# A macaron block on one core: attention weighings in four blocks a group instead of eight

## The diff under test

The weighings of a group are merged into four blocks. A block that ends in a unit off the diagonal takes the plain lag instead of the block lag. Tiles of probabilities are given out by `place_probs`: full units (512 or 384 wide) go round the ring of four, the units of 256 and 128 have a tile each. Room for these comes from the rings of the output projection, which have seven buffers instead of eight; the load of its piece 13 is issued later.

```diff
@@ class Plan
+    LATE = NKV // 2
...
+        self.place_probs()
...
             if last > block[0]:
-                at = sum(exps[:self.filled[last] + 1]) / sum(exps) + block_lag
+                at = sum(exps[:self.filled[last] + 1]) / sum(exps)
+                at += block_lag if self.units[last][1] == P * self.units[last][0] else plain_lag
...
     def blocks(self, g):
 
-        return [[0], [1, 2, 3], [4], [5], [6], [7], [8], [9, 10, 11]]
+        return [[0, 1, 2, 3], [4, 5], [6, 7], [8, 9, 10, 11]]
...
+    def place_probs(self):
+
+        self.tile, self.weighed, last = {}, {}, {}
+        for g in range(NKV):
+            full = 0
+            for u, (_, _, w) in enumerate(self.units):
+                if w > 2 * P:
+                    tile = full % self.PROBS + (self.PROBS if g >= self.LATE else 0)
+                    full += 1
+                else:
+                    tile = 2 * self.PROBS + (w == P)
+                self.tile[g, u], self.weighed[g, u] = tile, last.get(tile, 0)
+                last[tile] = len(self.units) * g + u + 1
@@ attention_to_end
-    RING = 8
+    RING = 7
...
+        probs += [place(f"short_probs{n}", [P, HPG, w], F32, at) for n, (w, at) in enumerate(((2 * P, 68 * KB),
+                                                                                                (P, 20 * KB)))]
...
         def probs_tile(g, u):
 
-            return probs[u % PROBS + (PROBS if g >= LATE else 0)]
+            return probs[plan.tile[g, u]]
...
-            for n in range(9, 14):
+            for n in range(9, 13):
                 load_piece(n)
             store_last()
             store_recip(NKV - 1)
+            load_piece(13)
...
-                        if hh == 0:
-                            act.wait_ge(probs_free, NU * g + u + 1)
+                        if hh == 0 and plan.weighed[g, u]:
+                            act.wait_ge(probs_free, PROBS + plan.weighed[g, u])
```

More of the change, by code:

```diff
@@ L1428, in attention_to_end @@
         o_res = [place("o_res0", [P, TILES, E], F32, 120 * KB), place("o_res1", [P, TILES, E], F32, 52 * KB)]
[L1429 to L1432, removed]
+        r_ring = ring("recip_sb", F32, (30, 32, 34, 36, 26, 28, 24))
+        c_ring = ring("ctx_sb", F32, (128, 130, 132, 134, 44, 46, 42))
+        c_cut = ring("ctxT_low", F32R, (128, 130, 132, 134, 44, 46, 42))
+        c_top = ring("ctxT_high", F32R, (12, 14, 16, 18, 48, 50, 8))
         down_w = [place("ffn2_down" + part, [P, FC, E], F32R, at) for part, at in (("H", 0), ("L", DOWN))]
@@ L1610, in _ @@
                         load_piece(n)
-            for n in range(4, RING):
+            for n in range(4, RING + 1):
                 load_piece(n)
```

## The program it belongs to

```python
scores = einsum('bhgtd,bhkd->bhgtk', qg, k) / sqrt(DH)      # 4 query heads per key head
scores = where(causal, scores, finfo(float32).min)
attn = softmax(scores, axis=-1)
ctx = einsum('bhgtk,bhkd->bhgtd', attn, v)
```

## Baseline

| what | before |
|---|---|
| median of 3 runs (range) | 1364.58 us (1363.79 to 1364.72) |
| the profiled execution | 1364.53 us, its span 1362.5 us |
| TensorE, share of the span | 97% |
| VectorE, ScalarE, GpSimd | 55%, 38%, 21% |
| granted clock of TensorE | 0.997 |
| 500 to 600 us: TensorE, VectorE, ScalarE busy | 94.10, 85.70, 64.78 us |
| one group in the middle (the turning of the maxima, L870, at 759.07 and again at 784.92) | 25.85 us |
| TensorE's waits for VectorE at the row-max products (L826), 480 to 960 us | 4.2 us |

### Its profile

The page is one execution under the profiler, slowest core; times in us unless marked ns, Lnnn a source line. Parts: engine busy times, 40 slices in busy tenths (PEclk is TensorE's granted clock), DMA queues, the critical chain, the costliest instruction groups (busy, mean ns, idle before and its releaser), DMA issues.

```text
span 1362.5 us, 19574 instructions
## 1 busy us (share of the span) xinstructions
PE 1325.2 (97%) x7017; PEld 877.2 (64%) x7017; DVE 748.1 (55%) x1954; ACT 519.2 (38%) x992; POOL 286.8 (21%) x315
## 2 busy tenths in 40 slices
PE   4899999999999999999999999999999999999999
PEld 3788888888887653333333333334778888788886
DVE  5443534445345778888899999983722222222212
ACT  3322222222212126677777777776211111112111
POOL 1111133134114111333322112112011111111111
PEclk9899999999999999999999999999999999999999
DMA  5212104064012510443234443436560010200100
GB/s 180 94 38 73 63 12 132 22 259 142 2 49 66 117 38 6 71 73 58 52 55 67 85 125 55 67 104 209 196 242 0 31 62 1 93 1 0 62 1 31
DMA packets 95648, 103.28 MB, mean 76 GB/s; under 512 B 50640, under 2 KB 58832, under 8 KB 94784
## 3 DMA queue, kind: packets, MB, share of 16 engines
q1 hardware_dynamic: 92112, 101.68, 27.6%
q10 hardware_dynamic: 3440, 0.36, 0.2%
HBM read 67.08 MB, written 34.41 MB: 74 GB/s over the span
## 4 chain that ended last, share of the span: by engine, by line
PE 90%; DVE 6%; issue 3%; ACT 1%; ACTq 1%; POOLq 0%; DVEq 0%; POOL 0%
PE psum L1858 18%; PE psum L1203 17%; PE psum L1179 9%; PE psum L1832 9%; PE psum L1742 9%; PE psum L1721 8%; PE psum L826 8%; PE psum L463 4%; PE psum L1456 3%; PE psum L340 2%; DVE masked_scores L847 1%; DVE rowmax L841 1%; PE psum L475 1%; PE psum L254 1%; PE psum L244 1%
## 5 line engine op out<-in xcount | busy, mean ns | idle before, releaser
L1891 ACT ACTIVATE probs<-psum 128x512 f32<-128x512 f32 (+1 forms) x608 | 304.7, 584 | 86.1 <-PE psum L1721 83.1
L847 DVE CUSTOM_DVE_ANT_0 masked_scores<-psum,mask 128x128 bf16<-128x128 f32 (+3 forms) x512 | 232.0, 484 | 39.1 <-PE psum L826 35.6
L826 PE MATMUL psum<-k_stack,q_stack 96*128 96x512 bf16 (+3 forms) x768 | 227.8, 328 | 6.6 <-DVE rowmax L847 3.1
L1721 PE MATMUL psum<-q_stack,k_stack 98*128 98x512 bf16 (+1 forms) x608 | 219.6, 371 | 0.3 <-ACT probs L1891 0.3
L841 DVE TENSOR_REDUCE rowmax<-psum 128x1 f32<-128x512 f32 x256 | 175.8, 687 | 5.5 <-PE psum L826 4.6
L1742 PE MATMUL psum<-probs,v_ones 128*32 128x512 f32 (+3 forms) x1536 | 150.6, 494 | 0.4 <-POOL probs L1675 0.4
L1675 POOL TENSOR_SCALAR_AFFINE_SELECT probs<-probs 128x512 f32<-128x512 f32 x128 | 82.0, 641 | 311.9 <-ACT probs L1891 311.9
L2064 DVE SCALAR_TENSOR_TENSOR ffn_hid<-ffn_hid,psum 128x512 f32<-128x512 f32 (+1 forms) x44 | 30.2, 687 | 188.5 <-ACT ffn_hid L1925 188.5
L826 PEld LDWEIGHTS psum<-k_stack,q_stack 96*128 96x128 bf16 x768 | 72.2, 98 | 92.4 <-issue 18.6
L1721 PEld LDWEIGHTS psum<-q_stack,k_stack 98*128 98x128 bf16 x608 | 57.0, 97 | 114.8 <-ACT probs L1891 81.3
L1681 POOL TENSOR_TENSOR ffn_hidL<-ffn_hid,ffn_hidH 128x512 fp32r<-128x512 f32 (+1 forms) x44 | 56.9, 1293 | 337.0 <-ACT ffn_hidH L1931 337.0
(11 more groups left out here) (157 smaller groups left out, 2571.8 us busy)
## 6 DMA issues: line engine op xcount, KB each, us to landing
q_stack<-q_parts SPq DMA_DIRECT2D x90, 128.0 KB, 4.4
q_parts<-parts SPq DMA_DIRECT2D x48, 128.0 KB, 1.8
ffn_x<-L_attn_x SPq DMA_DIRECT2D x4, 1024.0 KB, 6.0
ffn_res<-L_attn_x SPq DMA_DIRECT2D x4, 1024.0 KB, 8.2
x<-ffn_res SPq DMA_DIRECT2D x16, 256.0 KB, 2.1
context<-ctx_out SPq DMA_DIRECT2D x64, 64.0 KB, 2.7
o_res<-x SPq DMA_DIRECT2D x4, 1024.0 KB, 7.0
ctx_sb<-context SPq DMA_DIRECT2D x16, 256.0 KB, 6.7
```

The lines of the kernel that those rows point to most:

```text
L826: self.nc.tensor.matmul(self.psum[:, bank, self.columns(n)], self.q[g % SLOTS][0:SROWS, hh, P * qt:P * qt + P], self.k[g % SLOTS][0:SROWS, ...
L847: self.nc.vector.tensor_tensor_reduce(out=self.unused[:, n % plan.SRING, 0:keys], in0=scores, in1=self.mask[:, BANK - keys:BANK], scale=1. ...
L1721: nc.tensor.matmul(st_tile(g, n), k[slot][0:MROWS, P * kt:P * kt + P], q[slot][0:MROWS, hh:hh + together, q0:q0 + w], start=True, stop=Tru ...
L1891: nc.scalar.activation(probs_tile(g, u)[:, hh:hh + together, 0:units[u][2]], st_tile(g, a), ACT.Exp, scale=DH ** -0.5).then_inc(st_free, 1)
```

## Measured

Change in run time: +0.62%.

The changed kernel takes 1373.4 us (median of 4 runs, 1370.44 to 1373.89) against 1364.59 us before: a ratio of 1.0062, with a 95% interval of 1.0049 to 1.0076. It is slower by 8.8 us. The profiled execution has a span of 1371.9 us, against 1362.5 us.

The account below looks back on a forecast made before the run. The prediction took TensorE to bound attention: of 13.4 us saved (1351.1 us), 2.8 us would stay in groups 6 to 13 and 6.7 us in the others, 9.5 us in all, giving 1355 us, range 1350 to 1362 us.

Parts of the forecast that it names:

- four blocks fewer save 0.84 us a group: Attention on TensorE: 0.21 us a block apart from its columns, eight blocks becoming four; 13.4 us over 16 groups.
- about 0.35 us a group stays: Groups 6 to 13: VectorE runs dry at long blocks, TensorE waits for banks; about 0.35 us each kept, 2.8 us.
- The forecast group of 25.5 us: Groups 6 to 13, lasting 25.85 us before, were each to keep about 0.35 us of the saving.
- a gain of 2.8 us: What groups 6 to 13 together were to keep, at about 0.35 us each.
- its four banks to hold 2.5 us of work: At VectorE: four banks of scores hold some 2.5 us of row maxima, against long blocks of 2.4 us.
- the sum: Gains kept: 2.8 us in groups 6 to 13 and 6.7 us in the other groups, 9.5 us in all.
- keep all 0.84 us, 6.7 us with the last two groups: Groups 0 to 5 (more TensorE work) and the last two (fewer row maxima) keep the whole saving, 6.7 us.
- The shorter ring and the new tiles cost nothing: Output pieces' shorter ring and probability tiles: no cost, since each tile's earlier reader is weighed well before.
- The strongest way to slower: VectorE stands 0.8 us at each of four blocks; eight groups take 27.3 us, 11.6 us lost; 1369 us; slower 0.08.
- a group of 25.0 us: Groups 6 to 13 shortened from 25.85 us by the full saving, leaving VectorE 0.9 us of idle time.

## Looking back

### Why the prediction was wrong

The main cause of the slowdown: longer blocks of weighings keep scores from the two engines behind TensorE, VectorE and ScalarE, and these then hold TensorE back between the blocks for longer than the blocks save. In the eight groups of the middle VectorE has 24.0 us of work a group and stands without scores for 2.28 us instead of 1.86 us; work and standing together are the group, 26.25 us instead of 25.85 us. In groups 2 to 5 it is ScalarE's exponentials that made the group longer, 29.72 us instead of 29.17 us; taken of half the columns they let it fall to 29.11 us. With the old eight blocks put back in the changed kernel it took 1367.19 us instead of 1373.4 us, so the blocks cost about 6 us of the 8.8 us. A load issued later costs most of the rest: moved alone in the old kernel it made it slower by a ratio of 1.0017, some 2.3 us.

- *A block costs 0.21 us on TensorE beside its columns, so four blocks fewer save 0.84 us a group.* Right. Measured on the blocks themselves it is 0.92 us (9.60 to 8.68 us a group). With VectorE and ScalarE both given less work, a group of the middle fell to between 24.74 and 25.16 us, against 25.79 us with eight blocks and VectorE given less work. The Trainium skill, page "TensorEngine Tiling (Array Packing)", Key Properties, says that a change of tiling mode drains TensorE; the weighings, four products side by side on 32 columns each, stand between products on all columns, and the 0.21 us is what the trace shows at such a change.
- *In the eight groups of the middle VectorE takes part of it back, and about 0.35 us a group stays.* The mechanism was right; the step that failed is the size of VectorE's idle time. The forecast group of 25.5 us left it 1.4 us, which no row gave; the trace shows 2.28 us. All 0.84 us were lost and 0.40 us more in most groups: 3.88 us over the eight instead of a gain of 2.8 us. One row could have warned: VectorE stood 0.81 us behind a block of 1.44 us, although the prediction took its four banks to hold 2.5 us of work. That block stood between two products that share a bank (starts 766.93 and 768.57 us), of which VectorE takes none before both are done, and the merged blocks with 0.34 and 0.99 us of idle time stand so too. No run moved a block away from such a place, so how much of the 2.28 us is due to the places and how much to the length of the blocks stays open. That VectorE sets the pace is shown: with shorter row maxima, which take some 6 us of work from it, the same group fell from 26.25 to 25.43 us; with exponentials of half the columns on ScalarE the eight groups took 212.74 us instead of 212.79 us.
- *ScalarE was left out of the sum.* It stands at each block for 1.46 to 1.92 us and then paces TensorE at 0.49 us an exponential. Alone this cost the middle nothing, since VectorE was slower; there it shows once VectorE is given less work, as the last 0.3 to 0.7 us of a group. In groups 2 to 5 it cost 0.6 us a group at once.
- *Groups 0 to 5 have more work on TensorE and keep all 0.84 us, 6.7 us with the last two groups.* Wrong, and the largest error: the six lost 2.67 us, and the stretch that holds the last two became 0.04 us shorter instead of 1.7 us. The six had been taken as bound by TensorE. With shorter row maxima in the old kernel they fell from 191.72 to 184.37 us, so VectorE held them before the change, and a saving on TensorE could not stay there; ScalarE then took its share on top. The 4.2 us of waits for VectorE that were read ahead of the prediction, between 480 and 960 us, are those of the row-max products alone. TensorE's weight loads for these products waited far longer, 27.4 us, and mostly in these groups; these are their waits between 480 and 690 us of the old kernel (total us, times, longest).

```profile
PEld psum L826 <- DVE rowmax L847: 11.1, 22, 1.2
PEld psum L826 <- DVE rowmax L841: 11.0, 22, 1.0
```

- *The shorter ring and the new tiles cost nothing.* Wrong for the ring. It makes one load of the output projection be issued later. With only this load moved in the old kernel it took 1366.09 us against 1364.46 us (ratio 1.0017, 1.0008 to 1.0027): in the profiled execution the weights of the last layer came so late that TensorE stood 2.02 us ahead of its first down product instead of 0.76 us, and the products behind started 0.43 us apart instead of 0.23 us for a while. No cost of the tiles is seen: with eight blocks, the new tiles and the shorter ring the kernel took 1367.19 us, and its groups were as before (191.66 and 208.92 us for the six and the eight, against 191.72 and 208.91 us).
- *The strongest way to slower was that VectorE stands 0.8 us at each of four blocks, giving 1369 us, with a chance of slower of 0.08.* It was the right way for the middle, and its chance was far too low: a group of 25.0 us leaves VectorE only 0.9 us of idle time, while it already stood 1.86 us a group. That its 1369 us is near the measured 1373.4 us is luck in part: it has the eight middle groups lose 11.6 us, where they lost 3.88 us, and counts 6.7 us as won elsewhere, where nothing was won.

The Trainium skill, page "Perfetto Trace Analysis", Optimization Strategy, says that the same gap repeating on the engine that should be saturated can mean too few buffers for the next tile. Here the repeating gap stands on VectorE, at each group's blocks (0.99 and 0.74 us), while TensorE shows it only in its starts, up to 0.38 us to the next product instead of 0.22 us.

### What to carry to other kernels

When the engine behind the bottleneck is nearly as busy (93 of 100 us here), add up its work and its dry times per period: where that engine sets the pace, that sum (24.0 + 2.28 us here), not the bottleneck's saving, is the new period. Merging small blocks of one kind saves switches on TensorE, but the engines that take its other products can run dry meanwhile, so compare the block (2.30 us here) with the work that their buffers hold when it begins (1.63 and 2.20 us here), and look whether it falls between products that are taken only together. Do so for each engine and each stage: here VectorE made the middle longer, and ScalarE groups 2 to 5. An engine that reads 100% busy may still be waiting: compare the distances of starts.

### What the runs showed of the hardware

A wait of about 2 us on TensorE was dearer than itself. In the changed kernel it stood 2.20 us ahead of the first down product; 1.4 us later the products started 0.43 us apart instead of 0.23 us, and did so until 1010.65 us. These are its rows (start us, us, engine, line).

```profile
1006.74 0.47 PE L1852 MATMUL psum<-ffn_downH,ffn_hidH 128*128 128x512 f32 x1 [2.20 <-issue]
...
1008.09 0.63 PE L1852 MATMUL psum<-ffn_downH,ffn_hidL 128*128 128x512 f32 x1
1008.51 0.63 PE L1852 MATMUL psum<-ffn_downH,ffn_hidH 128*128 128x512 f32 x1
```

The stretch from 1000 to 1010 us has a granted clock of 0.89; in the kernel before, with a wait of 0.76 us at this place, it is 1.00. With exponentials of half the columns in the changed kernel the wait was 1.63 us, the clock there stayed at 1.00, and the stretch from the first down product to the end took 363.46 us instead of 365.16 us. The clock also fell in the changed kernel's first group, behind several shorter waits: TensorE waited 0.35, 0.72, 0.42 and 1.32 us for row maxima between 505 and 511 us, and then ran at the lower of its two levels, 1.2 GHz. These are its windows there (length and busy us, then the granted clock, the share of DMA and GB/s).

```profile
505.00:510.00 5.00, 2.57 (x12) 0.95 0.58 107
510.00:515.00 5.00, 4.62 (x16) 0.50 0.01 2
```

There it cost little in the end: the first group was 1.9 us longer, the next 1.4 us shorter. That VectorE set the pace of both fits its 4.85 and 5.00 us of work in these two stretches, but no run tried it. The Trainium skill, page "TensorE: Matmul & The Clock Gate", Part 1, tells of these two levels, the lower after idle time; the trace of the changed kernel shows both, and the lower one behind single waits of at most 2.20 us.
